# One planned order for five engines in causal differential attention, with diagonal maxima read from PSUM

### What is the reference?

```python
Q, K, V = proj(Wq), proj(Wk), proj(Wv)          # (2, 16 heads, 1024, 16)
Q1, Q2 = jnp.split(Q, 2, axis=-1)               # two maps of 8 columns per head
K1, K2 = jnp.split(K, 2, axis=-1)
A1 = jnp.where(causal, Q1 @ K1.T * scaling, -jnp.inf)
A2 = jnp.where(causal, Q2 @ K2.T * scaling, -jnp.inf)
attn = softmax(A1) - lam * softmax(A2)
O = attn @ V
O = O / sqrt(mean(O * O) + EPS) * rms_scale * (1 - LAMBDA_INIT)
x = layernorm(x + concat_heads(O) @ Wo.T)
```

### What does the change do?

Instead of one order per group, `plan()` simulates all 16 groups on all engines with fixed durations and returns the order of each engine's instructions. The maxima pass takes the diagonal along: its units reach to column 128 * (i + 1), and VectorE adds a mask and takes the maximum in one instruction from PSUM. The copy to `rest` and its mask go away. Several maps share one score unit where they fit into a bank, and products are cut into pieces of 256 columns. The loads' rows are turned (row of the head outermost, part inside), the operands are read over 72 or 74 rows instead of 128, and the seventh load of a group goes away. SyncE's order of loads and shifts changes too.

```diff
-def pe_order(n):
...
+def score_units(step):
+    out = []
+    for a, z in spans(P * step, N):
+        maps = min(MAPS, max(1, 1 << (BANK // (z - a)).bit_length() - 1))
+        out += [(step, c, c + maps, a, z) for c in range(0, MAPS, maps)]
+    return out
+
+def pieces(step):
+    out = []
+    for a, z in spans(P * step, N):
+        step_by = PIECE if step else BANK          # PIECE = 256
+        out += [(lo, min(lo + step_by, z)) for lo in range(a, z, step_by)]
+    return out
...
+def plan():
+    fill, wake, matmul, reshape = 203, 52, 9, 190
+    load_at = {0: 0, 1: 2000, 2: 30000}
...
+            dve = max(dve, now + fill) + 215       # the copy to mT
+            shifted[g] = dve + 4000
...
+                if what[0] == NT - 1 and g + NBUF < G:
+                    load_at[g + NBUF] = act + 14000
...
+    return pe_order, dve_order, act_order, pool_order
...
-            def load(g, buf):
+            def load(g):
...
-                    q_src = bass.AP(parts_dram.tensor, g * group + r * part, [[0, 3], [row, DH], [1, row]])
-                    k_src = bass.AP(parts_dram.tensor, g * group + 3 * part, [[part, 3], [row, DH], [1, row]])
+                    q_src = bass.AP(parts_dram.tensor, g * group + r * part, [[row, DH], [0, 3], [1, row]])
+                    k_src = bass.AP(parts_dram.tensor, g * group + 3 * part, [[row, DH], [part, 3], [1, row]])
...
-                sp.dma_start(q_op[buf][ROWS:SROWS, :, :].rearrange("p c n -> p (c n)"),
-                             q_op[buf][SROWS:SROWS + 2, :, :].rearrange("p c n -> p (c n)")).then_inc(s_load[buf], 16)
...
+            load(0)
+            load(1)
             for u in range(N_EARLY_QK, N_QK):
                 sp.wait_ge(s_blo, u - N_EARLY_QK + 1)
                 store(u)
-            shift(len(FIRST_UNITS) + 1 + SHIFT_LAG, 0)
+            load(2)
+            shift(0)
...
-            def body(it, u, n):
-                if n + 2 < G:
-                    sp.wait_ge(s_bfree, it * (UNROLL * N_B) + (b_before(n) - (n - u) * N_B + NRING))
-                    load(it * UNROLL + (u + 2), (u + 2) % NBUF)
-                if n + 1 < G:
-                    shift(it * (UNROLL * N_A) + (a_before(n) - (n - u) * N_A + a_items(n).index(("shift", None)) + 1), (u + 1) % NBUF)
...
+            for g in range(1, G):
+                if g + 2 < G and g > 0:
+                    sp.wait_ge(s_bfree, B_THROUGH[g - 1, NT - 1])
+                    load(g + 2)
+                shift(g)
...
-                            nc.scalar.activation(rest[:, (u * NT + s) % NDIAG, :], ring_b[idx % NRING][:, :], ACT.Copy).then_inc(s_bfree, 1)
...
+                if holds_diagonal(unit):
+                    for c in range(c0, c1):
+                        here = slice((c - c0) * w, (c - c0 + 1) * w)
+                        last = nc.vector.tensor_tensor_reduce(out=summed[:, slot, here], in0=src[:, here],
+                                                              in1=causal[:, BANK - w:BANK], scale=1.0, scalar=-3.0e38,
+                                                              op0=ALU.add, op1=ALU.max, accum_out=to[:, c, i, n:n + 1])
+                    return last
...
+                elif kind == "score":
...
+                    if what == score_units(0)[0]:
+                        pe.wait_ge(s_shift, 32 * (g + 1))
+                    score_unit(g, what, b_idx)
```

More of the change, by code:

```diff
@@ L34 @@
 COLS = 4
[L35 to L54, removed]
+MAX_TILES = [7, 6, 4, 5, 0, 3, 1, 2]
+SHIFT_LAG = 6
+PIECE = 256
+LEAD, LAG = 0.3, 0.26
+FAR = 1 << 40
 def spans(lo, hi):
@@ L86, in max_units @@
     for i in tiles:
-        for n, (a, z) in enumerate(spans(0, P * i)):
+        for n, (a, z) in enumerate(spans(0, P * (i + 1))):
             maps = max(1, 1 << (BANK // (z - a)).bit_length() - 1)
@@ L90, in max_units @@
     return out
[L93 to L106, removed]
-    if n + 2 < G:
-        items += [("early", x) for x in max_units(MAX_EARLY)]
-    if n + 1 < G:
[L110 to L120, removed]
@@ L123, in b_before, with holds_diagonal @@
[L123 to L130, removed]
+def holds_diagonal(unit):
+    return unit[-1] > P * unit[0]
+def score_units(step):
[4 more added lines that the diff above has]
+    return out
@@ new lines, in pieces, with width, before_vector, after_mask @@
+def pieces(step):
[4 more added lines that the diff above has]
+    return out
+def width(unit):
+    return (unit[-1] - unit[-2]) * (unit[-3] - unit[-4])
+MAX_ITEMS = [("max", x) for x in max_units(MAX_TILES)]
+N_SCORE = [len(score_units(s)) for s in range(NT)]
+def plan():
+    fill, wake, matmul, reshape = 203, 52, 9, 190
+    load_at = {0: 0, 1: 2000, 2: 30000}
+    streams = {"a": [], "b": [], "p": []}
+    total = sum(width(x) + 62 for _, x in MAX_ITEMS)
+    for g in range(G):
+        at = 0
+        for k, (_, unit) in enumerate(MAX_ITEMS):
+            streams["a"].append((g - 1 - LEAD + at / total, "max", g, unit))
+            at += width(unit) + 62
+    rows = [streams["a"].index(x) for x in streams["a"] if x[3] == MAX_ITEMS[-1][1]]
+    for g in reversed(range(G)):
+        at = min(rows[g] + 1 + SHIFT_LAG, len(streams["a"]))
+        streams["a"].insert(at, (streams["a"][at - 1][0], "shift", g, None))
+    total = sum(N - P * s for s in range(NT))
+    for g in range(G):
+        at = 0
+        for s in range(NT):
+            mine = score_units(s)
+            for k, unit in enumerate(mine):
+                streams["b"].append((g + (at + (N - P * s) * k / len(mine)) / total, "score", g, unit))
+            cut = pieces(s)
+            for k, span in enumerate(cut):
+                streams["p"].append((g + LAG + (at + (N - P * s) * k / len(cut)) / total, "product", g, (s, span)))
+            at += N - P * s
+    now, shape = 0, "cols"
+    a_free, b_free = [0] * NRING, [0] * NRING
+    dve, act, pool = 0, 0, 0
+    chain, chained, shifted = [], {}, {}
+    slot_free, mask_done, waiting = {}, {}, {}
+    copies, copied, outs, out_done, inverted, stages = [], {}, [], {}, [], []
+    pe_order, dve_order, act_order, pool_order = [], [], [], []
+    tile_end = {}
+    head = dict.fromkeys(streams, 0)
+    def before_vector(start):
+        nonlocal dve
+        if chain and start >= chain[0][0]:
+            at, g, k = chain.pop(0)
+            dve = max(dve, at) + 120
+            dve_order.append(("chain", g, k))
+            if k < 2:
+                chain.insert(0, (dve + 150, g, k + 1))
+            else:
+                chained[g] = dve + 150
+        elif inverted and start >= inverted[0][0]:
+            at, g = inverted.pop(0)
+            dve = max(dve, at) + 350
+            dve_order.append(("invert", g, None))
+            stages.append((dve + 100, g, 0))
+    def after_mask():
+        nonlocal pool
+        if stages and stages[0][0] <= pool:
+            _, g, k = stages.pop(0)
+            pool += (1060, 850, 735)[k]
+            pool_order.append(("norm", g, k))
+            if k < 2:
+                stages.insert(0, (pool + 100, g, k + 1))
+    def ready(name):
+        if name == "b" and outs and outs[0][0] <= max(now, b_free[-NRING] + wake):
+            return max(outs[0][0], b_free[-NRING] + wake)
+        if head[name] == len(streams[name]):
+            return max(outs[0][0], b_free[-NRING] + wake) if name == "b" and outs else FAR
+        _, kind, g, what = streams[name][head[name]]
+        if kind == "max":
+            return max(load_at.get(g, FAR), a_free[-NRING] + wake)
+        if kind == "shift":
+            return max(chained[g] + wake, a_free[-NRING] + wake) if g in chained else FAR
+        if kind == "score":
+            t = g * NT + what[0]
+            if g not in shifted or t >= NSLOT and t - NSLOT not in slot_free:
+                return FAR
+            return max(shifted[g], b_free[-NRING] + wake)
+        s, (a, z) = what
+        at = mask_done.get(g * NT + s, FAR)
+        if s == 0 and g and a % BANK == 0:
+            at = max(at, copied.get((g - 1, a // BANK), FAR))
+        return at + wake
+    def flush_copies(start):
+        nonlocal act
+        while copies and copies[0][0] <= start:
+            at, g, half = copies.pop(0)
+            act = max(act, at) + 477
+            act_order.append(("copy", g, half))
+            copied[g, half] = act + 130
+            if half:
+                outs.extend([(act + 130 + wake, g, 0), (act + 130 + wake, g, 1)])
+    while any(head[x] < len(streams[x]) for x in streams) or outs or copies or chain or inverted or stages:
+        times = {x: ready(x) for x in streams}
+        if min(times.values()) >= FAR:
+            before_vector(FAR)
+            flush_copies(FAR)
+            after_mask()
+            pool = max(pool, stages[0][0]) if stages else pool
+            continue
+        soon = max(now, min(times.values()))
+        able = [x for x in streams if times[x] <= soon]
+        if "b" in able and outs and outs[0][0] <= max(soon, b_free[-NRING] + wake):
+            name = "b"
```

(278 more changed lines are left out.)

233 lines of the change are left out of this document (75 added, 158 removed).

### What does the profiler show before the change?

The page is one execution under the profiler, slowest core; times in us unless marked ns, Lnnn a source line. Parts: engine busy times, 40 slices in busy tenths (PEclk is TensorE's granted clock), DMA queues, the critical chain, the costliest instruction groups (busy, mean ns, idle before and its releaser), DMA issues.

```text
span 686.2 us, 24497 instructions
## 1 busy us (share of the span) xinstructions
PE 613.1 (89%) x10444; PEld 330.2 (48%) x10444; DVE 507.5 (74%) x1179; ACT 485.4 (71%) x1092; POOL 236.8 (35%) x367
## 2 busy tenths in 40 slices
PE   5089937999999999999999999999988799999995
PEld 2045313444444454444444444445435346448995
DVE  7059843887888878887888788887894644578886
ACT  4354635999989999999999999999984575652000
POOL 4554223254353552644635435345250310000000
PEclk9589977999999999999999999999999999999998
DMA  5245440101101111011010110110000000000001
GB/s 184 96 150 188 132 126 22 72 29 48 61 25 64 38 41 67 23 58 50 29 73 28 49 58 25 67 42 37 2 3 1 2 0 1 0 1 1 17 16 32
DMA packets 17885, 33.60 MB, mean 49 GB/s; under 512 B 3152, under 2 KB 14032, under 8 KB 15440
## 3 DMA queue, kind: packets, MB, share of 16 engines
q1 hardware_dynamic: 16768, 31.52, 12.8%
q10 hardware_dynamic: 1008, 0.52, 0.3%
HBM read 24.17 MB, written 7.34 MB: 46 GB/s over the span
## 4 chain that ended last, share of the span: by engine, by line
PE 66%; DVE 19%; DMA 8%; ACT 3%; SPq 2%; issue 1%; POOL 0%; DVEq 0%; POOLq 0%; ACTq 0%
DVE m_raw L786 16%; PE bank L1142 15%; PE bank L1088 13%; PE bank L1206 13%; PE bank L1261 8%; PE bank L1246 8%; DMA arena<-arena 6%; PE bank L1107 2%; ACT arena L702 2%; PE bank L1068 2%; PE bank L1072 1%; PE bank L1168 1%; SPq L465 1%; SPq L466 1%; DMA xT<-in_XT 1%
## 5 line engine op out<-in xcount | busy, mean ns | idle before, releaser
L786 DVE TENSOR_REDUCE m_raw<-bank 128x1 f32<-128x512 f32 (+3 forms) x492 | 289.8, 646 | 100.6 <-PE bank L1088 75.7
L702 ACT ACTIVATE arena<-bank 128x512 f32<-128x512 f32 (+3 forms) x768 | 326.0, 508 | 41.7 <-PE bank L1206 37.9
L1088 PE MATMUL bank<-arena 128*32 128x128 bf16 (+3 forms) x4608 | 195.5, 275 | 48.1 <-DMA arena<-arena 37.1
L1206 PE MATMUL bank<-arena 128*32 128x512 bf16 (+3 forms) x3072 | 223.0, 331 | 2.9 <-ACT arena L702 1.7
L596 POOL TENSOR_SCALAR_AFFINE_SELECT arena<-arena 128x512 f32<-128x512 f32 x128 | 84.9, 663 | 238.9 <-ACT arena L702 162.7
L1142 PE MATMUL bank<-arena 128*32 128x512 f32 (+3 forms) x1536 | 158.8, 492 | 1.2 <-POOL arena L596 1.1
L1088 PEld LDWEIGHTS bank<-arena 128*32 128x32 bf16 x4608 | 94.8, 96 | 134.7 <-DVE m_raw L786 54.2
L1206 PEld LDWEIGHTS bank<-arena 128*32 128x32 bf16 x3072 | 80.3, 95 | 121.1 <-ACT arena L702 57.5
L692 ACT ACTIVATE rest<-bank 128x512 f32<-128x512 f32 x116 | 70.6, 609 | 23.8 <-issue 19.0
L591 POOL TENSOR_SCALAR_AFFINE_SELECT rest<-rest 128x512 f32<-128x512 f32 x116 | 74.0, 638 | 35.4 <-ACT rest L692 34.2
L786 DVE TENSOR_REDUCE m_raw<-rest 128x4 f32<-128x512 f32 x116 | 78.5, 677 | 5.3 <-POOL rest L591 5.3
(11 more groups left out here) (137 smaller groups left out, 388.0 us busy)
## 6 DMA issues: line engine op xcount, KB each, us to landing
arena<-parts SPq DMA_DIRECT2D x96, 192.0 KB
parts<-arena SPq DMA_DIRECT2D x16, 384.0 KB, 4.7
w<-in_W SPq DMA_DIRECT2D x1, 1024.0 KB, 7.1
out<-o_all SPq DMA_DIRECT2D x4, 256.0 KB, 2.3
xT<-in_XT SPq DMA_DIRECT2D x2, 256.0 KB, 4.2
xT<-in_XT SPq DMA_DIRECT2D x1, 512.0 KB, 5.7
arena<-mT SPq DMA_DIRECT2D x32, 8.0 KB, 1.9
arena<-arena SPq DMA_DIRECT2D x16, 16.0 KB
```

The costliest lines, as they stand in the source:

```text
L702: nc.scalar.activation(probs[slot][:, c, a - P * s:z - P * s], ring_b[idx % NRING][:, 0:z - a], ACT.Exp, scale=SCALE).then_inc(s_bfree, 1)
L786: return nc.vector.tensor_reduce(out=m_raw[:, c0:c1, i, n], in_=src[:, 0:(c1 - c0) * w].rearrange("p (c k) -> p c k", k=w), axis=AX.X, op= ...
L1088: last = nc.tensor.matmul(dst[out, at:at + z - a], q_op[buf][:, c, i * P + 32 * j:i * P + 32 * (j + 1)], k_op[buf][:, c, a:z], start=True, ...
L1206: last = nc.tensor.matmul(ring_b[b_idx % NRING][32 * j:32 * (j + 1), 0:hi - lo], k_op[u % NBUF][:, c, s * P + 32 * j:s * P + 32 * (j + 1)] ...
```

### How fast was the old version?

| what | us |
|---|---|
| median of 3 runs (lowest to highest) | 688.88 (688.13 to 688.9) |
| the profiled execution's own time | 687.93 |
| its span in the profile | 686.2 |
| busy: TensorE matmul | 613.1 (89%) |
| busy: VectorE | 507.5 (74%) |
| busy: ScalarE | 485.4 (71%) |
| busy: GpSimd | 236.8 (35%) |

### What happened to the run time?

The kernel now needs 22.0% more time.

The changed kernel takes 840.42 us (median of 4 runs, 835.03 to 848.67) against 688.5 us of the kernel before: 1.2195 times as long, 95% interval 1.211 to 1.2279. One of the four runs, that of 848.67 us, was in a slower state and does not count in this ratio. The profiled execution took 838.33 us, its span is 836.6 us.

The account below looks back on a forecast made before the run. TensorE's order was taken to bound the attention, with a stop per group: 25 + 6 = 31 us, about +48 us over 14 groups. With 22 us given back, 688.9 + 48 - 22 = 715 us; predicted 712 us, range 665 to 745.

Parts of the forecast that it names:

- The cause: In SyncE's program, the shift of group g now waits behind the load of group g+2, stopping TensorE; about +48 us.
- the length of the stop: Between two groups' scores: six load issues, two shift issues and a landing, 7.2 us, less 1 to 2 us other work.
- more if the shift queues: Between two groups' scores, the 7.2 us grows if the shift queues behind the loaded bytes; no size given.
- 25 + 6 = 31 us: Attention cycle per group: a perfect TensorE order plus the stop, 3.4 us more than before, about +48 us over 14 groups.
- A perfect order: In the attention, TensorE's order decides the cycle, and a perfect one might reach 25 us a group.
- The faster first loads: Ahead of the steady part, load waits of 13.9 and 12.9 us shrink as turned loads spread better: about -22 us.
- ScalarE was to fall by 5.5 to 6.5 us a group: In the attention, without the diagonals' copy and with merged exponentials, ScalarE falls from about 25.5 to 19 or 20 us.
- The way to a faster kernel that the forecast named: Between groups, enough maxima and products cover the 7.2 us; cycle 26.5 us, time about 655 us; chance of faster 0.28.

### Why was the prediction wrong?

The forecast was 712 us, in a range of 665 to 745, and slower; the kernel took 840.42 us.

**The cause was named rightly.** The forecast said that SyncE now issues the shift of a group (the DMA of the row maxima `mT`, on which that group's first score matmul waits) behind the load of a later group, and so behind the last exponential of the group before, and that TensorE, which works in order, stops there. That is the main cause of the outcome. With these two exchanged in SyncE's program, and nothing else, the changed kernel took 637.1 us, so the place of that DMA costs about 203 us. With that one part put alone into the old kernel, it went from 688.6 to 947.76 us (one run).

**The first step that failed is the length of the stop.** The forecast summed six issues of loads, two of the shift and a landing of 1.9 us to 7.2 us, and took off 1 to 2 us for other work. (A landing is timed from the start of its issue, so this counts 0.6 us twice.) In the trace 11.0 us lie between the last exponential and the first score, and TensorE waits 10.0 us in each of the 13 groups whose shift is late, 130.2 us in all. The landing is what was mis-sized: 6.0 us, because SyncE issues the shift right behind 1.2 MB of loads. The forecast had the words "more if the shift queues", but the sum left them out. With the shift as late but ahead of the load (707.45 us, one run) it landed after 1.9 us and TensorE waited 2.1 us a group.

**The second step that failed is one that was not there: the clock.** The forecast wrote the cycle as 25 + 6 = 31 us, as if the work behind the stop went on at its old speed. The cycle was 39.9 us, and 41.6 us in the groups with the late shift. During the rest the granted clock fell from 2.4 to 1.2 GHz and stayed low for 12 to 15 us of the work that followed. The same 9476 matmuls were busy for 669.8 us against 600.3 us with the shift put ahead of the load: 69.5 us. With the shift left late and the stop filled with matmuls that nobody needs, the kernel took 805.79 us (one run): faster, although no wait was taken away. The Trainium skill, page "TensorE: Matmul & The Clock Gate", section "HAM oscillation — how this bites in real kernels", tells of a kernel in which each wait for a DMA sends the engine back to the lower clock, time after time. The trace agrees, with 0.50 granted behind each of the 13 stops of about 10 us.

**The remaining terms held in the main.** A perfect order was to reach 25 us a group; with the shift put ahead of the load it is 26.2 us on average, against 27.6 before, and 25.75 in the steady part. The faster first loads were to give back 22 us; with the shift put ahead the second group's shift is issued at 97.6 us instead of 115.2, or 17.6 us earlier. ScalarE was to fall by 5.5 to 6.5 us a group. It fell by less: from 485.4 to 430.8 us in all, or 3.4 us for each of 16 groups. The way to a faster kernel that the forecast named, enough other work between the groups to cover the wait, did not happen: no engine did any work from 264 to 270 us of the trace.

Put together for a group with the late shift: 25.75 us without the stop, 10.0 of waiting, and a remainder of 5.9 us, which is put down to the clock, make 41.6 us, where the forecast had 25 + 6 = 31. Over the whole kernel 637.1 + 130.2 of waiting + 69.5 of clock = 836.8 us, against 840.42 us. That this comes out is no proof of its own, since a span is nothing but TensorE's busy and idle time. That the clock matters is shown by the run with the stop filled; its size is an estimate.

### What carries over to other kernels?

A planned order covers only the engines that the plan simulates. Here the plan let the shift arrive 4 us after its copy, while the queue that issues it was waiting for something else, and the order of the shift and the load on that queue decides between 637 and 840 us. So put small transfers that somebody waits for ahead of bulk loads on the same queue, and check for each issue what the queue has to wait for first. When a stop on TensorE is priced, add what the clock costs behind it.

### What was not expected of the hardware?

- A small DMA behind a bulk load lands late: 1.9 us alone, 5.4 to 6.2 us behind the turned loads of 1.2 MB, up to 13.2 us behind the old ones (the later of the shift's two DMAs).
- Turned, the loads move about 160 GB/s at a DMA share of 0.53, in the old order about 86 GB/s at 0.20. The Trainium skill, page "DMA: Bandwidth & Descriptors", section "Why a DMA increments its semaphore by 16 and not by 1", says that a DMA runs on the largest number of engines, up to 16, that divides the slowest dimension of both sides. For these shapes that is 3 (slowest dimension 3 at the source) and, turned, 8. The trace agrees: 3/16 is 0.19 and 8/16 is 0.50. The bytes per second grew less than the share, by a factor of 1.9 against 2.7.
- A stop of about 2 us, with the shift late but ahead of the load, cost the clock in one group and not in its neighbour (32.1 and 27.8 us), and in 8 of 13 groups of that run.
- The longer stop did not cost more of the clock here. Once low, the clock stayed low for 17 to 20.5 us, in the changed kernel (stops of 10 us) as in the old kernel with the late shift (stops of 19 us). So 12 to 15 us of it fell on work behind the shorter stops, and 3 to 5 us behind the longer ones.
- Adding a mask and taking the maximum in one instruction on VectorE is not free. Of the changed kernel's largest groups of instructions by form, from 240 to 360 us (busy us, mean ns, idle before):

```profile
L826 DVE TENSOR_REDUCE m_raw<-bank 128x1 f32<-128x512 f32 x43 | 28.7, 686 | 8.7 <-PE bank L1101 8.5
...
L822 DVE CUSTOM_DVE_ANT_0 rest<-bank,causal 128x512 bf16<-128x512 f32 x24 | 15.6, 686 | 0.4
...
L822 DVE DVE_READ_ACCUMULATOR2_ANT m_raw<- 128x1 f32 x92 | 7.7, 83 | 0.0
```

For 512 columns it takes 686 ns, as the plain maximum does, and then a second instruction of 83 ns that reads the accumulator. VectorE is busy 520.6 us instead of 507.5; the relief is on ScalarE and GpSimd.
